# Expert stage: the broadcast weights copied to SBUF by ScalarE, the multiply with them given to GpSimd

### Which function is being tuned?

```python
for j in range(2):                                   # rounds
    gate = xf @ router_W[j] + router_b[j]
    sel = top-2 of (gate + gate_bias[j])             # 6 experts
    weights = softmax(where(sel, gate, -inf))
    h = einsum('nh,ehi->eni', xf, exp_Wup) + exp_bup
    h = silu(einsum('eni,eij->enj', h, exp_Wg) + exp_bg) * h
    eo = einsum('eni,eih->enh', h, exp_Wdown) + exp_bdown
    combined = einsum('ne,enh->nh', weights, eo)
    # share_out: two shared experts of the same form, weight 1
    y = xf + combined + share_out
    xf = y * rsqrt(mean(y * y) + EPS) * norm_w[j]
```

### Which lines change?

For a routed unit, ScalarE copies bank 2 to one of two SBUF tiles (`wb_e`), and GpSimd multiplies the unit's tile by it. TensorE's next `wb` product waits for ScalarE's copy instead of the finished tile. GpSimd's list now has these multiplies in it, and the roots of the norms are placed between them. Three semaphores are merged or renamed.

```diff
+        wb_e = [[flat(sa[s])[:, 0:N], flat(sbb[s])[:, 0:N]] for s in range(STREAMS)]
...
 # GpSimd
+                    def scaled(s, j, u):
+                        nth = EXPERTS * j + u - SHARED + 1
+                        pool.wait_ge(sig["t_half"][s], nth)
+                        pool.wait_ge(sig["wb_kept"][s], nth)
+                        nc.gpsimd.tensor_tensor(t_e[s][u % 2], t_e[s][u % 2], wb_e[s][u % 2], ALU.mult).then_inc(
+                            sig["t_out"][s], 1)
+
+                    for s in both:
+                        root(s)
+                    for j in range(ROUNDS):
+                        for u in range(SHARED, UNITS):
+                            for s in both:
+                                scaled(s, j, u)
+                            if j == 0 and u == SHARED + 3:
+                                for s in both:
+                                    ahead_root(pool, s, 1)
                         for s in both:
                             root(s)
...
 # TensorE
-                                        pe.wait_ge(sig["t_out"][s], n)
+                                        pe.wait_ge(sig["wb_kept"][s], EXPERTS * j + u - SHARED)
...
 # ScalarE, at the end of each unit
+                            if u >= SHARED:
+                                for s in both:
+                                    act.wait_ge(sig["wb"][s], EXPERTS * j + u - SHARED + 1)
+                                    if n >= SHARED + 2:
+                                        act.wait_ge(sig["t_out"][s], n - 1)
+                                    nc.scalar.activation(wb_e[s][u % 2], ps[s][:, 2, :], ACT.Identity).then_inc(
+                                        sig["wb_kept"][s], 1)
...
 # VectorE
-                                if u < SHARED:
-                                    mul.then_inc(sig["t_out"][s], 1)
-                                else:
-                                    halves[s] = done(s, mul)
+                                mul.then_inc(sig["t_out" if u < SHARED else "t_half"][s], 1)
...
-                            if u >= SHARED:
-                                for s in both:
-                                    need(s, halves[s])
-                                    dve.wait_ge(sig["wb"][s], EXPERTS * j + u - SHARED + 1)
-                                    nc.vector.tensor_tensor(t_e[s][u % 2], t_e[s][u % 2], ps[s][:, 2, :],
-                                                            ALU.mult).then_inc(sig["t_out"][s], 1)
```

More of the change, by code:

```diff
@@ L61 @@
     "var", "rstd", "xn", "xT", "h", "mixed", "r_ready", "k_ready", "v_ready", "sr", "kp", "args",
-    "decays", "den", "inv", "act_own", "rwkv", "wo", "mixed2", "kf", "relu", "squared", "cr", "sig", "cv", "x_new",
+    "decays", "den", "inv", "rwkv", "wo", "mixed2", "kf", "relu", "squared", "cr", "sig", "cv", "x_new",
     "qT", "kT", "vT", "k_kept", "high", "low", "v_kept", "windows", "dup", "dup_out", "dup_out2", "bias_split", "s_ready", "s_max",
     "mT", "mT_out", "st_ready", "probs", "pv", "heads_out", "logs", "inverse", "divided", "attn",
-    "gate", "gate_max", "gate_exp", "w_split", "wT", "wT_out", "up", "h_out", "g_ready", "silu", "wb", "t_out",
+    "gate", "gate_max", "gate_exp", "w_split", "wT", "wT_out", "up", "h_out", "g_ready", "silu", "wb", "wb_kept", "t_half", "t_out",
     "z_part", "z_done",
@@ L184, in network @@
         silu_e = [[mv[s][:, :], num[s][:, :, :].rearrange("p b t -> p (b t)")] for s in range(STREAMS)]
+        wb_e = [[flat(sa[s])[:, 0:N], flat(sbb[s])[:, 0:N]] for s in range(STREAMS)]
         t_e = [[sr[s][:, :], kf[s][:, 0, :]] for s in range(STREAMS)]
         setup = {n: ctx.enter_context(nc.semaphore("set_" + n)) for n in
-                 ("loads", "dup_loads", "pads", "consts", "own", "half", "wx", "we")}
+                 ("loads", "dup_loads", "pads", "own", "half", "wx", "we")}
         w_loaded = [ctx.enter_context(nc.semaphore(f"w_loaded{l}")) for l in range(LAYERS)]
@@ L295, in _ @@
                     nc.vector.tensor_scalar(WPAD[:, l, :], WPAD[:, l, :], NEGW[:, l:l + 1], None,
-                                            ALU.subtract).then_inc(setup["consts"], 1)
-                dve.wait_ge(setup["consts"], LAYERS)
+                                            ALU.subtract).then_inc(setup["own"], 1)
+                dve.wait_ge(setup["own"], LAYERS + 1)
                 wp = WPAD[:, :, :].rearrange("p l (b t) -> p (l b) t", t=PAD)
@@ L387, in _ @@
                                 sig["windows"][s], 1)
-                    for n in range(norms - seen[0]):
+                    def scaled(s, j, u):
[13 more added lines that the diff above has]
+                                    ahead_root(pool, s, 1)
                         for s in both:
                             root(s)
-                        if n < 2:
+                        if j == ROUNDS - 1:
                             for s in both:
-                                ahead_root(pool, s, n + 1)
+                                ahead_root(pool, s, 2)
+                    for s in both:
+                        root(s)
                 @block.tensor
@@ L694, in _ @@
                             nc.scalar.activation(den[s][:, :, :], den[s][:, :, :], ACT.Ln).then_inc(
-                                sig["act_own"][s], 1)
-                            act.wait_ge(sig["act_own"][s], l + 1)
+                                sig["inv"][s], 1)
+                            act.wait_ge(sig["inv"][s], 2 * l + 1)
                             nc.scalar.activation(den[s][:, :, :], den[s][:, :, :], ACT.Exp, scale=-1.0).then_inc(
@@ L817, in _ @@
                     norms = [0, 0]
-                    halves = [0, 0]
                     steps[:] = [0, 0]
@@ L930, in _ @@
                                 ALU.mult))
-                            dve.wait_ge(sig["inv"][s], l + 1)
+                            dve.wait_ge(sig["inv"][s], 2 * l + 2)
                             need(s, n_sr)
```

### What did one profiled run look like?

One profiled execution on the slowest core, in us unless ns is written; L12 is line 12 of the kernel. 1 busy time (PEld: TensorE's weight loads), 2 busy tenths in 40 slices (PEclk: granted clock), 3 DMA queues, 4 the chain that ended last, 5 costly groups with the idle time before them and its releaser, 6 DMA issues. The chain is left out here.

```text
span 1837.3 us, 19644 instructions
## 1 busy us (share of the span) xinstructions
PE 1269.7 (69%) x6976; PEld 844.3 (46%) x6976; DVE 1209.3 (66%) x3077; ACT 817.5 (44%) x1290; POOL 149.4 (8%) x185
## 2 busy tenths in 40 slices
PE   1766677789266667688836676769864666776986
PEld 1434356455144445655514444565542344465553
DVE  6888753565688865356568886535666888644565
ACT  2554444534255544544335554445424445444542
POOL 2000010010100001000000000000010000100001
PEclk8877787989588778789958787779886788877998
DMA  4000000000000000000000000000000000000000
GB/s 171 1 0 1 6 18 1 1 1 1 24 1 1 0 6 18 1 1 1 1 24 1 1 0 17 7 1 1 1 5 21 1 1 0 23 1 1 1 1 12
DMA packets 14828, 17.13 MB, mean 9 GB/s; under 512 B 2158, under 2 KB 11516, under 8 KB 14588
## 3 DMA queue, kind: packets, MB, share of 16 engines
q1 hardware_dynamic: 13852, 10.40, 1.9%
q10 hardware_dynamic: 864, 5.31, 0.8%
HBM read 13.61 MB, written 2.10 MB: 9 GB/s over the span
## 5 line engine op out<-in xcount | busy, mean ns | idle before, releaser
L400 PE MATMUL ps<-CONST,xn 128*128 128x128 f32 x320 | 82.1, 414 | 280.1 <-DVE xn L847 179.9
L410 PE MATMUL ps<-mk,W 128*128 128x512 f32 x320 | 193.2, 742 | 59.1 <-DVE mk L862 59.1
L400 PEld LDWEIGHTS ps<-CONST,xn 128*128 128x128 f32 x320 | 53.9, 206 | 299.8 <-DVE xn L847 183.9
L369 POOL TENSOR_TENSOR rstd<-veps,HALF 128x4 f32<-128x4 f32 x96 | 99.1, 1032 | 1125.8 <-DVE veps L839 961.3
L642 ACT ACTIVATE hp<-ps,VECS 128x512 f32<-128x512 f32 x64 | 49.8, 778 | 270.5 <-PE ps L400 270.5
L987 DVE TENSOR_REDUCE smax<-ps 128x16 f32<-128x2048 f32 x32 | 73.2, 2287 | 105.7 <-PE ps L466 105.7
L405 PE MATMUL ps<-W,kf 128*128 128x128 f32 x1024 | 127.4, 278 | 16.9 <-ACT kf L652 16.9
L410 PEld LDWEIGHTS ps<-mk,W 128*128 128x128 f32 x320 | 71.2, 236 | 146.9 <-issue 135.7
L410 PE MATMUL ps<-mr,WE 128*128 128x512 f32 x256 | 131.7, 640 | 0.0
L405 PEld LDWEIGHTS ps<-W,kf 128*128 128x128 f32 x1024 | 119.0, 192 | 23.1 <-ACT kf L652 23.1
L847 DVE TENSOR_SCALAR xn<-x,mvar,rstd 128x128 f32<-128x128 f32 x320 | 89.2, 361 | 29.0 <-POOL rstd L369 26.9
(11 more groups left out here) (179 smaller groups left out, 2676.7 us busy)
## 6 DMA issues: line engine op xcount, KB each, us to landing
W<-wl ACTq DMA_DIRECT2D x4, 832.0 KB, 7.5
x<-xs SPq DMA_DIRECT2D x10, 256.0 KB, 3.2
ctxs<-ctxT SPq DMA_DIRECT2D x8, 256.0 KB, 3.6
kf<-bias_rows SPq DMA_DIRECT2D x8, 256.0 KB, 2.8
out<-xn SPq DMA_DIRECT2D x8, 256.0 KB, 2.3
WE<-we ACTq DMA_DIRECT2D x1, 1536.0 KB, 13.7
kf<-dup SPq DMA_DIRECT2D x2, 512.0 KB
WX<-wx ACTq DMA_DIRECT2D x1, 320.0 KB, 10.2
```

The costliest lines, as they stand in the source:

```text
L369: nc.gpsimd.tensor_tensor(rstd[s][:, :], veps[s][:, :], HALF[:, :], ALU.pow).then_inc(sig["rstd"][s], 1)
L400: last = nc.tensor.transpose(ps[s][:, bank, b * P:(b + 1) * P], src[s][:, b, :], IDENT)
L410: return nc.tensor.matmul(ps[s][:, bank, :], w, src, start=start, stop=stop)
```

### What were the times without the change?

| | |
|---|---|
| time, median of 3 | 1835.89 us (1832.73 to 1837.51) |
| span of the profiled execution | 1837.3 us |
| TensorE matmul busy | 1269.7 us (69%) |
| VectorE busy | 1209.3 us (66%) |
| ScalarE busy | 817.5 us (44%) |
| GpSimd busy | 149.4 us (8%) |

### What was expected?

TensorE was taken to bound the units, period 6.07 us. Four units losing 2.0 us plus 1.4 us at the round's end gave 3.4 us a round, 27 us over eight rounds: 1863 us, range 1845 to 1892.

### Faster or slower?

The edit cost 3.8% of the run time.

The kernel takes 1904.85 us (1902.47 to 1905.63, 4 runs) against 1834.31 us before (4 runs): a ratio of 1.0382, with a 95% interval of 1.0367 to 1.0397. That is 70.5 us more, where 27 were forecast; the time lies outside the range of 1845 to 1892. The profiled execution has a span of 1903.9 us, 66.6 more than before.

The account below looks back on a forecast made before the run.

Parts of the forecast that it names:

- TensorE bounds the units: In one unit of a round, TensorE streams without a gap, period 6.07 us; the other engines fit inside it.
- The copy by ScalarE: In each routed unit, a ScalarE copy of the 128x512 PSUM bank takes 598 ns.
- The multiply on GpSimd: In each routed unit, taken as 1.2 us, between bounds of 0.59 and 1.42 us; the skill's figure gives about 1.12.
- The loss in a unit: Second stream's product comes 0.5 us late for TensorE's down-projection; recurring in four units, it loses 2.0 us a round.
- I expect GpSimd to start first mostly, so VectorE waits and that is harmless: On shared SBUF access in the units: GpSimd usually goes first, so VectorE's waiting adds nothing to the forecast.
- the collision: VectorE and GpSimd share SBUF access: 40 second-stream multiplies each waiting 0.69 us could add 28 us more.
- The chain itself: In one unit: ScalarE's second hidden output ends at 435.79, copy at 436.4, two GpSimd multiplies and handoffs near 438.9.
- The handoff at the round's end: Copy and two GpSimd multiplies (3.0 us) replace two VectorE ones (1.3 us), less 0.3 us hidden: 1.4 us more.

### Why was the prediction wrong?

The main cause of the 70.5 us is that a multiply in TensorE's loop went from VectorE, 0.69 us for 128x512, to GpSimd, 1.26 us by itself and 1.71 us when VectorE collides with it. That made TensorE wait, and at each round's end the wait also halved its clock. With the same copies by ScalarE but the multiply left on VectorE the kernel took 1849.7 us instead of 1904.85. The forecast was 27 us more.

- That TensorE bounds the units before the change, with a period of 6.07 us and all other engines hidden in it, was right. The copy by ScalarE does hide there: with it alone the period stayed 6.08 us. The direction, slower, was right too.
- The multiply on GpSimd was put at 1.2 us from bounds of 0.59 and 1.42 us, and it measured 1.26 us undisturbed. The Trainium skill (GPSIMD Engine Reference, Performance versus the Vector engine) gives 4497 ns at 2048 columns, from which 1.12 us was estimated; the trace is 0.14 us above that.
- The loss in a unit was put at 0.5 us for four units of a round, 16 us in all. It was 1.15 us in most units (period 7.22 us), and the units lost 37.7 us. The step that failed is "I expect GpSimd to start first mostly, so VectorE waits and that is harmless". In 24 of the 48 routed units VectorE's multiply for the next unit began 0.11 us before GpSimd's second one and held it for 0.45 us. When VectorE was made to wait for GpSimd, the second multiply took 1.27 us, the period 6.78 us, and the trace showed 10.6 us less in the units; with the clock kept full, taking the collision away was worth 10.7 us.
- Undisturbed, the loss in a unit is still 0.71 us and not 0.5. The chain itself ended when it was forecast, 5.72 us after the up-projection's start (445.94 to 451.66 in the run in which VectorE waits). But the next up-projection came 1.05 us behind that, where the forecast left 0.80 (from 438.45, half way through the down-projection, to 439.25). Four handoffs of a round lost this or more, as many as forecast, and the first routed unit lost 0.3 us besides.
- The collision was priced in the prediction, as 28 us more if each of 40 second multiplies waited for a whole VectorE multiply of 0.69 us; it was then left out of the sum. Of the second multiplies 24 waited, 0.45 us each. The Trainium skill (SBUF — State Buffer, SBUF: two separate sides) says that a VectorE operation with two SBUF inputs and a GpSimd operation that reads SBUF exclude each other, the first to start going first. The trace agrees both ways: 1.71 instead of 1.26 us on GpSimd, and 1.51 instead of 0.69 us for the VectorE multiply behind it.
- The handoff at the round's end was put at 1.4 us a round, 11 us in all. To the start of the down-projection it measured 1.42 and 1.25 us, 10.7 us in all, so the size was right. The picture was not quite: this delay holds the copy and the first GpSimd multiply only, and the second adds 0.33 us within the down-projection, seen where the clock is full (2.38 instead of 2.05 us). The whole delay at the full clock is so 1.6 to 1.75 us a round, and that 1.4 met the measured start so closely is partly luck.
- The clock had no term, and this is the other half of the miss. In the prediction a wait of TensorE cost only its own length. At the round's end TensorE waited 1.86 or 2.68 us, its granted clock fell to 1.2 GHz, and the two products behind the wait took 3.78 us each instead of 2.05: together 3.46 us more in each of eight rounds, 27.7 us. Of these, 0.33 us a round would have been lost at the full clock too. With two unused products placed in the wait and nothing else altered, the down-projection started as late as without them, the clock stayed full, and the kernel took 1877.65 us, 27 us less.
- Outside these stretches 9.4 us came back, which the prediction did not have either.

So the measured 70.5 us are about 27 us of clock, 11 us of collision, and 32 us that remain with both taken away (1866.96 us against 1834.76): the longer chain through the copy and the GpSimd multiplies, in the units and at the rounds' ends, less what came back elsewhere. Up to 3 us of the 32 (an estimate: eight multiplies of 1.65 us instead of 1.27 in that run) are still collisions, with a VectorE multiply of the same unit.

One thing stays open: exactly which wait lowers the clock. Before the change a wait of 1.26 us at the end of a pair's first round (a pair is one pass of the loop over two streams, with two rounds) left it full; with the copy alone one of 1.25 us at the end of the second was followed by a fall. No run here separates what differed ahead of them.

### What carries over to other kernels?

An engine at 8% busy is not free help: a multiply moved to it costs what its own duration adds to the loop that bounds the stage, and in a loop of four engines each handoff counts, so draw the chain for one period with the new durations before moving anything. Look too for what the slower owner now overlaps with; here a wait added to the engine with slack, so that its two-input multiplies stay clear of GpSimd's, made the kernel 10.7 us faster with the clock kept full. And where TensorE waits at a stage's end, price the products behind the wait at the lower clock as well; a few unused products in the wait can cost less than the clock.

### What did the runs show of the hardware that was not expected?

- The granted clock fell in a wait of 1.86 us (0.78 of full speed on average over the wait, 0.50 after it), and in another run behind one of 1.25 us; it stayed full through waits of 0.5 to 0.8 us, and before the change through one of 1.26 us. What a fall costs varies: after the same 1.86 us it was 3.5 us in the changed kernel and 1.6 us when most units were 0.44 us shorter, where the clock was full again about as the second product behind the wait began.
- The collision has two sides: 0.45 us on GpSimd's multiply and 0.8 us on VectorE's next one. Only GpSimd's cost time here: with VectorE made to wait instead, its multiplies ended later still after the up-projection (7.15 us and not 6.72) and the kernel was faster.
- GpSimd's multiply of 128x512 float32 takes 1.26 us and a VectorE multiply 0.69 us, whether its second input is in PSUM or SBUF.
